# Two narrow attentions of a hybrid network: each put into one block of instructions, and two of every four value products in plain 32-bit form instead of one

**Trace summary.** How to read it: one execution, slowest core, us unless ns; L and a number is a source line. 1 busy time by engine, 2 the same in 40 slices (tenths; PEclk the granted TensorE clock), 3 DMA queues, 4 the chain that set the end, 5 groups by cost and what they waited for, 6 DMA issues and landing times. The chain is left out here.

```text
span 2448.5 us, 36793 instructions
## 1 busy us (share of the span) xinstructions
PE 1964.7 (80%) x11757; PEld 1605.6 (66%) x11757; DVE 1348.0 (55%) x3436; ACT 1116.2 (46%) x2902; POOL 785.1 (32%) x891
## 2 busy tenths in 40 slices
PE   2699997895588569999699499999988649888946
PEld 1568885795377547878489488788876336566633
DVE  6676776224455367677612465566664446565543
ACT  1245554121255225555322377777773126666731
POOL 0344442330155235444133000000003104566631
PEclk6799998897699679999799799999999868899977
DMA  0200001992122020000299200000000112323211
GB/s 25 95 1 1 1 1 35 318 331 89 27 60 55 25 95 1 1 1 1 74 319 325 69 14 14 13 13 13 21 1 26 46 21 43 67 60 74 56 37 41
DMA packets 108245, 153.73 MB, mean 63 GB/s; under 512 B 13422, under 2 KB 65940, under 8 KB 107572
## 3 DMA queue, kind: packets, MB, share of 16 engines
q1 hardware_dynamic: 101492, 137.60, 19.1%
q0 software_dynamic: 4416, 12.06, 1.3%
q10 hardware_dynamic: 2176, 2.10, 0.3%
HBM read 118.76 MB, written 19.20 MB: 56 GB/s over the span
## 5 line engine op out<-in xcount | busy, mean ns | idle before, releaser
L1970 POOL TENSOR_TENSOR pt_lo<-grown,pt_hi 128x256 fp32r<-128x256 f32 (+2 forms) x288 | 260.1, 918 | 229.9 <-ACT pt_hi L2035 228.2
L845 POOL TENSOR_TENSOR prob<-prob,share 128x128 f32<-128x128 f32 (+3 forms) x256 | 184.7, 721 | 268.6 <-DVE share L899 267.7
L2134 DVE TENSOR_REDUCE shift<-ps 128x1 f32<-128x256 f32 (+3 forms) x384 | 168.9, 447 | 156.3 <-PE ps L2224 155.2
L940 ACT ACTIVATE pt_hi<-ps 128x128 fp32r<-128x128 f32 (+3 forms) x256 | 112.1, 438 | 217.8 <-PE ps L994 217.4
L2219 PE MATMUL ps<-keys_in,queries_in 128*128 128x256 f32 (+3 forms) x384 | 138.6, 363 | 74.7 <-DVE shift L2134 47.4
L892 DVE TENSOR_REDUCE shift<-ps 128x1 f32<-128x128 f32 (+3 forms) x256 | 125.1, 489 | 127.1 <-PE ps L986 120.0
L2029 ACT ACTIVATE grown<-ps 128x256 f32<-128x256 f32 (+2 forms) x288 | 129.0, 448 | 131.5 <-PE ps L2248 128.4
L984 PE MATMUL ps<-kt,qt 128*128 128x128 f32 (+3 forms) x512 | 184.7, 443 | 0.4 <-ACT prob L931 0.4
L1536 PE MATMUL ps<-xt,up 128*128 128x128 f32 x1472 | 175.5, 278 | 0.0
L1536 PEld LDWEIGHTS ps<-xt,up 128*128 128x128 f32 x1472 | 171.8, 195 | 0.2
L2510 POOL TENSOR_TENSOR prob<-prob,share 128x512 f32<-128x512 f32 x32 | 35.8, 1119 | 405.7 <-DVE share L2663 405.7
(11 more groups left out here) (473 smaller groups left out, 5562.0 us busy)
## 6 DMA issues: line engine op xcount, KB each, us to landing
up<-in_L_ffn_w SPq DMA_DIRECT2D x92, 512.0 KB, 6.0
dn<-in_L_ffn_w SPq DMA_DIRECT2D x46, 512.0 KB, 5.1
outs<-o SPq DMA_DIRECT2D x24, 240.0 KB, 2.6
wq<-in_L_ffn_wq SPq DMA_DIRECT2D x2, 2048.0 KB
wo<-in_L_ffn_wo SPq DMA_DIRECT2D x2, 2048.0 KB, 15.8
given<-rows SPq DMA_DIRECT2D x4, 1024.0 KB
queries_in<-u SPq DMA_DIRECT2D x16, 256.0 KB
queries_in<-u SPq DMA_DIRECT2D x8, 512.0 KB
```

Of the source, the lines that this page charges most:

```text
L845: nc.gpsimd.tensor_tensor(prob[:, d, 0:keys(n)], prob[:, d, 0:keys(n)], share[:, d, :].to_broadcast([P, keys(n)]), ALU.mult).then_inc(p_no ...
L1970: G.tensor_tensor(pt_lo[halves(n)], grown[:, n % TPB, 0:queries_of(tile(n)[2])], pt_hi[halves(n)].bitcast(F32), ALU.subtract).then_inc(pt_ ...
L2134: V.tensor_reduce(shift[:, g % 2, n % GROUP:n % GROUP + 1], ps[:, SB + s_use(n) % 2, 0:keys], axis=AX, op=ALU.max, negate=True).then_inc(s ...
```

**Timings so far.**

- median of 3 runs: 2455.66 us (2454.51 to 2457.99)
- the profiled execution's own time: 2450.27 us
- its span in the trace: 2448.5 us
- busy, share of the span: PE 80%, PEld 66%, DVE 55%, ACT 46%, POOL 32%
- mean granted TensorE clock: 0.887 of full speed
- B: normalisation from, first score product, last value product: 587.9, 647.25, 817 us
- D: normalisation from, first score product, last value product: 1952.7, 2017.12, 2352 us

**Reference program.**

```python
# B, _L0_attn_b_ref (D = 16, g = 4)
q = (hidden_states @ Wq)...;  k = jnp.repeat(k, g, axis=1);  v = jnp.repeat(v, g, axis=1)
scores = jnp.einsum('bhqd,bhkd->bhqk', q, k) * (1.0 / math.sqrt(D))
scores = scores + alibi[None] + sliding[None, None]
scores = jnp.where((j > i)[None, None], -jnp.inf, scores)
w = jax.nn.softmax(scores, axis=-1)
out = jnp.einsum('bhqk,bhkd->bhqd', w, v)
return out.transpose(0, 2, 1, 3).reshape(B, S, H) @ Wo
# D takes x with Wq1, Wq2, Wk, Wv, Wlam, Wo: two causal attentions of 16 heads of width 16
# on the same keys and values; out = first - sigmoid(x @ Wlam) * second, then @ Wo
```

**Modification.** All buffers of a narrow attention are allocated once, and the value, gate, attention and output parts stand in one block.
- GpSimd makes the constants of the query and key buffers in `prepare`, beside the normalisation, and clears the strips; VectorE did the keys and the strips before.
- The weights of the first projections are split first; value tiles stand between the projections, and the gate's products after them.
- The output product of the first batch row stands ahead of the end of the second; the last multiplication comes in two parts.
- GpSimd's addition for a half comes 9 (D) or 7 (B) steps after it is read, not 4.
- `WIDE` is 2, not 3: the third tile of a head (256 queries) also goes in plain form, without `pt_hi` and `pt_lo`, so 96 tiles change form (32 in B, 64 in D).

```diff
-    TDEEP, WIDE = 3, TPB - 1
+    TDEEP, WIDE = 3, TPB - 2
-    AHEAD, PLACED, SPLIT, GAP = (26, 10, 20, 2) if shape.keys_each else (12, 6, 10, 1)
+    AHEAD, PLACED, SPLIT = (26, 10, 20) if shape.keys_each else (12, 6, 10)
+    INVERT, GAP = (9, 2) if shape.keys_each else (7, 1)
...
+            def prepare(pool, made):
+
+                G = nc.gpsimd
+                G.iota(row[:, :], pattern=[[0, 1]], base=0, channel_multiplier=1).then_inc(made, 1)
+                G.memset(queries_in[:, :, :, :, :].bitcast(F32), 0.0)
...
+                for s in range(SLOTS):
+                    G.tensor_copy(keys_in[:, s, :], ones[:, s % 2:s % 2 + 1].to_broadcast([P, TOK]))
+
+            normalise(core, x, "ln", 1e-5, ahead=load, beside=prepare)
...
-            STEPS = ALL_TILES + LEAD + PV + READ + 6 * GAP + 4
+            STEPS = ALL_TILES + LEAD + PV + 2
+            EARLY = PRE + STAGED
...
+            def v_tiles(n):
+
+                return (0, 1) if n == 0 else (2, 3) if n == 1 else range(4, NT)
+
+            def early(step, value):
+
+                for n in range(EARLY):
+                    step(n)
+                    for t in v_tiles(n):
+                        value(t)
...
             @block.gpsimd
...
+                for strip in (strip_hi, strip_lo):
+                    G.memset(strip[:, :].bitcast(F32), 0.0).then_inc(cleared, 1)
...
-                        if s == finished(u) + READ + 4:
+                        if s == finished(u) + READ + INVERT:
                             add(u)
-                        if s == finished(u) + READ + 5 + 4 * GAP:
+                        if s == finished(u) + READ + INVERT + 1 + 4 * GAP:
                             multiply(u)
+                add(HALVES - 1)
+                for k in range(2):
+                    multiply(HALVES - 1, k, 2)
...
             @block.vector
...
-                done.then_inc(padded, 1)
-                for strip in (strip_hi, strip_lo):
-                    V.memset(strip[:, :].bitcast(F32), 0.0)
...
+                dve.wait_ge(w_in, 16 * len(loads))
+                V.tensor_scalar(raw[:, :, 0:NQ], raw[:, :, 0:NQ], SCALE, None, ALU.mult).then_inc(scaled, 1)
...
                 for j in range(STAGED):
                     for c in range(DC):
                         split(0, j, c)
-                for j in range(STAGED):
-                    give(projection(0, j), 0, j)
+                for n, (hi, lo, src) in enumerate(splits):
+                    dve.wait_ge(w_hi_ready, n + 1)
+                    V.tensor_tensor(lo, src, hi.bitcast(F32), ALU.subtract).then_inc(w_ready, 1)
+                early(give_early, low_value)
...
+                for n in range(2):
+                    if wlam_d is not None:
+                        weigh(n)
+                for n in range(2):
+                    low_output(n)
+                for k in range(4):
+                    invert(HALVES - 1, k)
+                for t in range(TPB):
+                    update(t)
+                for n in range(2, 4):
+                    if wlam_d is not None:
+                        weigh(n)
+                for n in range(2, 4):
+                    low_output(n)
+                for t in range(TPB, NT):
+                    update(t)
...
             @block.tensor
...
-                for b in range(PRE):
-                    project(b, 0, b, DC)
-                for j in range(STAGED):
-                    project_half(0, j)
+                early(project_early, value)
+                if wlam_d is not None:
+                    pe.wait_ge(w_ready, 2)
+                    for k in range(OT * BATCH):
+                        weight(k)
```

More of the change, by code:

```diff
@@ L135, in _, with normalise @@
             sp.wait_ge(stored, 16)
-def normalise(core, src, norm, eps, rms_eps=None, weight_dram=None, ahead=None, keep=None):
+def normalise(core, src, norm, eps, rms_eps=None, weight_dram=None, ahead=None, keep=None, beside=None):
     nc, u, ps = core.nc, core.u, core.ps
@@ L157, in normalise, with _ @@
         rows_ready, turned, hi_ready = st.sem("rows_ready"), st.sem("turned"), st.sem("hi_ready")
+        made = st.sem("made")
         block = st.block()
         mean, var = mv[:, :, 0], mv[:, :, 1]
+        @block.gpsimd
+        def _(pool):
+            if beside is not None:
+                beside(pool, made)
         @block.sync
@@ L1623, in narrow_attention @@
         y = mem.sb("y", [ROWS, TURNS, TOK])
-        lam = mem.sb("lam", [P, OT, TOK])
+        lam = mem.sb("lam", [P, OT, TOK]) if wlam_d is not None else None
         wo_hi = mem.sb("wo_hi", [ROWS, OT, D], F32R)
         wo_lo = mem.sb("wo_lo", [ROWS, OT, D], F32R)
-        with Stage(core) as st:
[L1629 to L1657, removed]
@@ new lines, in narrow_attention @@
+        ws_hi = mem.sb("ws_hi", [P, DC, STAGED + (0 if shape.keys_each else 1), P], F32R)
+        ws_lo = mem.sb("ws_lo", [P, DC, STAGED + (0 if shape.keys_each else 1), P], F32R)
+        upper = mem.sb("upper", [P, SEQ], F32R)
+        spare = core.u[:, :, :].rearrange("p t d -> p (t d)").bitcast(F32R).rearrange("p (n k) -> p n k", k=SEQ)
+        kh, kl, q = spare[:, 0, :], spare[:, 1, :], spare[:, 2:2 + TILES, :]
+        keys_in = mem.sb("keys_in", [P, SLOTS, TOK], F32R)
+        queries_in = mem.sb("queries_in", [P, PAIRS, QUERIES, TILES, SEQ], F32R)
@@ new lines, in narrow_attention @@
+        strip_hi = mem.sb("strip_hi", [P, ZEROS + NT * SLOTS * STRIP], F32R)
+        strip_lo = mem.sb("strip_lo", [P, ZEROS + NT * SLOTS * STRIP], F32R)
+        grown = mem.sb("grown", [P, WIDE, SEQ])
+        narrow = mem.sb("narrow", [P, 2, TPB - WIDE, (TPB - WIDE) * P])
+        pt_hi = mem.sb("pt_hi", [P, 2, WIDE, SEQ], F32R)
+        pt_lo = mem.sb("pt_lo", [P, 2, WIDE, SEQ], F32R)
+        shift = mem.sb("shift", [P, 2, GROUP])
+        m_hi = mem.sb("m_hi", [GROUP, 2, P], F32R)
+        m_lo = mem.sb("m_lo", [GROUP, 2, P], F32R)
@@ new lines, in narrow_attention, with place_in @@
+        o = mem.sb("o", [P, 2, SEQ])
+        rest = mem.sb("rest", [ROWS, SEQ])
+        sums = mem.sb("sums", [ROWS, SEQ])
+        row = mem.sb("row", [P, 1], mybir.dt.int32)
+        second = mem.sb("second", [P, 1])
+        ones = mem.sb("ones", [P, 2])
+        causal_t = mem.sb("causal_t", [P, P], BF16)
+        window_t = mem.sb("window_t", [P, P], BF16)
+        def place_in(tile, rows, at, *shape):
+            size = math.prod(shape)
+            flat = tile.rearrange("p g n -> p (g n)")[0:rows, at:at + size]
+            names = "abc"[:len(shape)]
+            return flat.rearrange(f"p ({' '.join(names)}) -> p {' '.join(names)}", **dict(zip(names, shape)))
@@ new lines, in narrow_attention @@
+        wv_hi, wv_lo = (place_in(pt[:, 0, :, :], P, 0, DC, VW) for pt in (pt_hi, pt_lo))
+        wl_hi, wl_lo = (place_in(pt[:, 1, :, :], P, 0, DC, H, W) for pt in (pt_hi, pt_lo))
+        wo = place_in(grown[:, :, :], ROWS, 0, OT, D)
+        wl = place_in(grown[:, :, :], P, OT * D, DC, H) if wlam_d is not None else None
+        loads = [(raw[:, :, k * D:(k + 1) * D], d) for k, d in enumerate(wq_ds)]
+        loads += [(raw[:, :, WK:WK + KW], wk_d), (raw[:, :, WV:WV + VW], wv_d)]
+        if wlam_d is not None:
+            loads.append((wl, wlam_d))
@@ new lines, in narrow_attention @@
+        loads = [(dst, d.rearrange("(c p) n -> p c n", p=P)) for dst, d in loads]
+        if shape.keys_each:
+            loads.append((wo, wo_d.rearrange("(t p) n -> p t n", p=ROWS)))
+        else:
+            group = D // SLOTS
+            loads += [(wo[s * W:(s + 1) * W], wo_d[s * group:(s + 1) * group, :].rearrange("(t d) n -> d t n", d=W))
+                      for s in range(SLOTS)]
+        splits = [(wv_hi, wv_lo, raw[:, :, WV:WV + VW])]
+        if wlam_d is not None:
+            flat = lambda a: a.rearrange("p c h d -> p (c h) d")
+            splits.append((flat(wl_hi), flat(wl_lo),
+                           wl.rearrange("p c h -> p (c h)").unsqueeze(2).to_broadcast([P, DC * H, W])))
@@ L1659, in load @@
+        splits.append((wo_hi[:, :, :], wo_lo[:, :, :], wo))
+        with Stage(core) as st:
+            w_in = st.sem("w_in")
             def load(sp):
@@ L1661, in load @@
                     sp.dma_start(dst, src).then_inc(w_in, 16)
[L1663 to L1742, removed]
@@ new lines, in prepare @@
+            def prepare(pool, made):
+                G = nc.gpsimd
+                G.iota(row[:, :], pattern=[[0, 1]], base=0, channel_multiplier=1).then_inc(made, 1)
+                G.memset(queries_in[:, :, :, :, :].bitcast(F32), 0.0)
+                pool.wait_ge(made, 1)
+                G.tensor_copy(second[:, :], row[:, :]).then_inc(made, 1)
+                pool.wait_ge(made, 2)
+                for a in range(2):
+                    G.tensor_scalar(ones[:, a:a + 1], second[:, :], 6.0 * W + 1.0 + a, None, ALU.subtract).then_inc(made, 1)
+                pool.wait_ge(made, 4)
```

(167 more changed lines are left out.)

51 lines of the change are left out of this document (6 added, 45 removed).

**Estimate beforehand.** TensorE was taken to bound the tile loops but idle behind preparation at both attentions' starts. Savings of 26 + 26 + 5.6 + 7, about 64 us, less 9 and 4 given back, net -51, rounded to -50: 2406 us, between 2392 and 2424.

**Outcome.** New time over old: 0.9695, so faster.

The median went from 2455.09 us (2452.26 to 2457.99) to 2380.17 us (2375.11 to 2385.4), four runs each: a ratio of 0.9695 with a 95% interval of 0.9671 to 0.9719, or 75 us less. The forecast was 2406 us, no lower than 2392.

The account below looks back on a forecast made before the run.

Parts of the forecast that it names:

- constants off VectorE and by value and gate products under the chain of projections and transfers: Starts of both narrow attentions: TensorE's idle time behind preparation shrinks, saving 26 us in B and 26 in D.
- GpSimd's constants outlast the normalisation: Before both narrow attentions: GpSimd's constants may end later than the normalisation, giving back 2 us in each layer.
- Plain products cost 18 us over 96 tiles, of which 9 hide ahead of the 384-key score: Tile loops: two plain products cost 0.19 us more per tile, 18 us over 96; score waits leave 9 us counted.
- GpSimd's later addition of the returned sums: B's end: TensorE waits 5.6 us for GpSimd, itself waiting for returned sums; adding later removes that.
- Output products under the last transfers: Ends of both narrow attentions: output products of the first batch row overlap the last transfers, saving 3.5 us per layer.
- The strongest other side: Both loops: plain products lower TensorE's granted clock, lengthening 500 us by 13%, 65 us, to about 2470 us; slower: 0.03.

Follow-up runs that it names:

- the four kernels that have the changed loops: The changed kernel, and it with constants back on VectorE, values and gates first, or output products last; loops sum to 495.8, 500.2, 496.9 and 493.7 us.

**Why the prediction was wrong in size and right in direction.**

The change took 75 us off the time (2455.1 to 2380.2 us); about 50 were forecast (to 2406 us). The main cause is at the start of both attentions: in the traces, 52 of the 71 us that the span lost. With the value and gate products put back ahead of the first projection the starts grew by 24 us and the kernel took 2406.2 us; with the constants and strips put back on VectorE they grew by 18 us and the kernel took 2398.9 us. The two together are 42 of 52; how much of the other 10 is the seam between two blocks was not tried. The steps that failed are those for the two tile loops: they were forecast to grow by 3 us, and they shrank by 10.

- **At the starts, 52 us saved by constants off VectorE and by value and gate products under the chain of projections and transfers.** The mechanism and the sum were right: the starts went from 59.3 to 34.3 us and from 64.4 to 37.5, 52 in all, against 48 net. The division was not. In the second attention the forecast gave 17 us to VectorE's clearings and 9 to the products; put back alone, the constants and clearings cost 8.6 us there and the products 13.0. That the sum came out so close is partly luck.
- **Up to 4 us given back, because GpSimd's constants outlast the normalisation.** The size is near, the path is another: in the first attention GpSimd's last copy ended at 600.3 us and the normalisation at 603.5, but the copies slowed VectorE beside them. Its eight tiles of a normalisation took 5.55 us beside the copies and 2.68 without, 2.9 per layer where 2 was put down.
- **Plain products cost 18 us over 96 tiles, of which 9 hide ahead of the 384-key score.** This step failed. Put alone into the kernel before, the plain form gave a ratio of 0.9993 (0.9977 to 1.001); the two loops grew by 3.8 us, which is inside the 6.5 us by which equal loops differ between kernels. TensorE's busy time rose by 12.1 us and not 18, at a granted clock that was 0.01 to 0.02 higher. The forecast took 283 ns for both fp32r products of a tile, where the first lasts 368. The place named was wrong too: the score's idle time stayed at 24.7 us, because 25.5 of its 26.5 us were six stalls of 2.0 to 5.5 us, in which VectorE had stood for returned sums, and not a little time beside every product. Some 8 us of the longer products came out of TensorE's idle time, 1.8 of them ahead of that score and the rest spread over several waits. In the changed kernel, going back to one plain tile in four gave 2387.8 us; whether the second plain tile gains there, the overlapping intervals leave open.
- **GpSimd's later addition of the returned sums removes one wait of 5.6 us at the first attention's end.** That wait went, and came back at 5.1 us with the addition and the inversions put back early, but the term was too small. The same shift also moves VectorE's four inversions per half, and VectorE's maxima, for which the scores wait, stand behind them in its line. Put back early, the idle time ahead of the 384-key score was 25.3 us again, against 0.5, and the two loops took 508.5 us against a mean of 496.7 in the four kernels that have the changed loops: 12 us. Only some 4 of them are idle time of TensorE, since with late sums it waits longer for another transfer, that of the transposed maxima (in the second loop 4.7 us in the kernel before, 20.5 in the changed one). The larger part is that the same products take 8.5 us less busy time at a higher granted clock (0.92 and 0.93, against 0.89 and 0.92); why the clock was higher stays open. Early sums shortened the end of the first attention by 4.3 us, so the net is some 8 us. The whole kernel took 2384.8 us with them, which its interval does not separate from 2380.2.
- **Output products under the last transfers: 3.5 us in each layer.** Mis-sized for the first attention. With the output products of the first batch row held back, its end grew by 11.2 us and the second's by 2.4; the kernel took 2392.9 us. The forecast gave both layers the same 3.5 us, but the output products of the first last 22.3 us in the kernel before (835.4 to 857.7), at half the clock, and those of the second 8.5:

```profile
core 0: us, PE busy (x) PEld busy (x) DVE busy (x) ACT busy (x) POOL busy (x), PEclk, DMA share, GB/s
2371.00:2379.50 8.50, 7.47 (x48) 7.26 (x48) 7.49 (x16) 1.49 (x3) 0.00 (x0) 0.79 0.00 0
835.40:857.70 22.30, 20.80 (x96) 20.50 (x96) 6.59 (x12) 1.54 (x3) 0.00 (x0) 0.50 0.00 1
```

- **The strongest other side, a lower clock through both loops.** It did not come: the granted clock of the loops was 0.88 and 0.90 before, and 0.92 and 0.93 after. No row showed the 13% that it was priced at.

By terms the three stretches lost 72 us where 51 were forecast: loops 10 less instead of 3 more, ends 10 less instead of 7, starts 52 less instead of 48. The span lost 71. The other 4 us of the 75 come from which executions were profiled: that of the kernel before was 4.8 us below its median (2450.3 against 2455.1), that of the changed kernel 0.9 below.

**What to carry to other kernels.**

Look for an engine that stands idle while another clears or fills buffers between two stages, and for independent products that can go into a chain of hand-overs: here that was 52 of 71 us. Before a group's idle time is spread over its instructions, look at how many waits it is and how long the longest: a total of 26.5 us was mostly six stalls, behind an instruction that waited for a transfer in program order. When a stall is removed, look where the waiting goes: here most of it moved to another transfer, and the larger part of the gain came with a higher clock. When a step constant moves work, list every engine whose work moves with it, and time the products of a seam by the clock they really run at.

**What the runs showed of the hardware.**

The output products of the first attention, with operands of 64 rows, stayed at a granted clock of 0.50 (1.2 GHz) over 22.3 us in which TensorE was busy for 20.8, in the kernel before, and at 0.50 in the changed kernel too; those of the second attention, with 128 rows, rose from 1.2 to 2.4 GHz within their stretch of the kernel before, 0.79 on average. The Trainium skill, page "TensorE: Matmul & The Clock Gate", section "What's actually happening", says that activity releases the throttle; the second stretch agrees, the first does not, though it was the busier. What in it kept the clock low, the rows or something else, was not tried.

A VectorE tile of a normalisation (tensor-scalar, 128x256, 32 bits) lasted 1.12 us beside a GpSimd copy of 1.09 us, and 0.41 without one: with four copies beside the eight tiles, four tiles were long and the others as short as ever.
